# Three pages read straight and turned by TensorE, an exponential as a power on GpSimd, and a residual sum on VectorE

## The diff under test

- Exp(-|gamma|) leaves ScalarE. GpSimd computes the power of e with exponent -|gamma|, ahead of the filling of the blank pages and of the first `with_bias`.
- Pages 0 to 2 are loaded by one plain transfer, turned by six float16 matmuls against a float16 identity, and copied into `xp` by VectorE (pages 0 and 2) and ScalarE (page 1). The matmuls stand behind the unchanged 16 of `stay_awake`. Three transposing transfers bring the other pages. GpSimd makes the float16 identity.
- In layer 3, for the first two pairs, residual plus expert output is summed by GpSimd into `r`, and VectorE adds the adapter's output from PSUM; TensorE's `first_part` and `block3_straight` go for these pairs.
- The means and variances are counted on VectorE's common semaphore.

```diff
-GROUPS = ((0, 1), (1, 3), (3, 7), (7, 13), (13, PAGES))
+HEAD = 3
+
+GROUPS = ((HEAD, 7), (7, 13), (13, PAGES))
...
         rowbase = sb("rowbase", [P, 1])
+        euler = sb("euler", [P, B])
         ones8, minus_half = sb("ones8", [P, 8]), sb("minus_half", [P, 2])
...
         both, x2T, z3, xhat = x_tok, xT, f, x_tok
+        head_at = (PAGES + 2 * B + 1) * P
+        head = w0_flat[:, head_at:head_at + HEAD * P].rearrange("p (j n) -> p j n", n=P)
+        head16 = w0_flat[:, head_at:head_at + HEAD * P].bitcast(F16).rearrange("p (j h n) -> p j h n", j=HEAD, h=2)
+        ident16 = sb("ident16", [P, P], F16)
         adapt, h3 = (w0_flat[0:A3 + 1, (PAGES + i * B) * P:(PAGES + (i + 1) * B) * P].rearrange("a (b n) -> a b n", n=P) for i in range(2))
...
+        head_ps = [bank[i][:, 0:2 * P].rearrange("p (h n) -> p h n", h=2) for i in (0, 7, 3)]
         up_ps, y_ps = [bank[1 + i] for i in range(DEEP)], [bank[4 + i][:, 0:P] for i in range(DEEP)]
...
             sp.wait_ge(S("scattered"), 16 * 2 * B)
+            sp.dma_start(head.bitcast(I32), paged[0:HEAD * P, 0:P].rearrange("(j p) w -> p j w", p=P)).then_inc(S("head_in"), 16)
             for k, (start, end) in enumerate(GROUPS):
...
             g.memset(minus_half[:, :], -0.5).then_inc(S("small"), 1)
+            g.memset(euler[:, :], float(np.e)).then_inc(S("euler"), 1)
             g.memset(ones8[:, :], 1.0).then_inc(S("small"), 1)
...
             pool.wait_ge(S("gam_abs"), 1)
+            pool.wait_ge(S("euler"), 1)
+            g.tensor_tensor(gam_t[:, 1, :], euler[:, :], gam_t[:, 1, :], ALU.pow).then_inc(S("gam_exp"), 1)
             g.memset(blank[:, :, 0:P], 0).then_inc(S("blank"), 1)
...
                 g.tensor_scalar(minus_ident[:, :], ident, -1.0, None, ALU.mult).then_inc(S("idents"), 1)
+                g.tensor_scalar(ident16[:, :], ident, 1.0, None, ALU.mult).then_inc(S("idents"), 1)
                 g.iota(rows[:, :, :, P], [[2 * P, B], [P, 2]], base=0, channel_multiplier=1
...
+            for n in range(2):
+                two = slice(2 * n, 2 * n + 2)
+                pool.wait_ge(S("both"), n + 1)
+                pool.wait_ge(S("x1b"), 2)
+                g.tensor_tensor(r[:, two, :], both[:, two, :], x1[:, two, :], ALU.add).then_inc(S("x2"), 1)
             for n in range(NP):
...
-                act.wait_ge(S("gam_abs"), 1)
-                a.activation(gam_t[:, 1, :], gam_t[:, 1, :], ACT.Exp, scale=-1.0).then_inc(S("gam_exp"), 1)
                 act.wait_ge(S("small"), 9)
...
+            act.wait_ge(S("head_ps"), 2)
+            a.activation(xp[:, :, P:2 * P], head_ps[1], ACT.Copy).then_inc(S("head_act"), 1)
+
             def relu_high(j):
...
                 for b in (2 * g, 2 * g + 1):
-                    ins = a.activation(xhat[:, b, :], pair(4 + g)[:, b % 2, :], ACT.Identity, bias=r3_b[:, b:b + 1], scale=rstd[:, 3, b:b + 1])
+                    ins = a.activation(xhat[:, b, :], r[:, b, :], ACT.Identity, bias=r3_b[:, b:b + 1], scale=rstd[:, 3, b:b + 1])
                 ins.then_inc(S("xhat"), 1)
...
             def step(j):
+                if j in (0, 2):
+                    pe.wait_ge(S("head_dve"), j // 2 + 1)
+                if j == 1:
+                    pe.wait_ge(S("head_act"), 1)
                 for k, (start, _) in enumerate(GROUPS):
...
             pe.wait_ge(S("w_low"), 4 * C)
+            pe.wait_ge(S("idents"), 3)
+            pe.wait_ge(S("x1b"), 2)
+            pe.wait_ge(S("head_in"), 16)
+            for j in range(HEAD):
+                for h in range(2):
+                    ins = mm(head_ps[j][:, h, :], head16[:, j, h, :], ident16[:, :])
+                ins.then_inc(S("head_ps"), 1)
             page_steps(step)
...
             pe.wait_ge(S("adapt"), 1)
-            first_part_turned(0, False)
-            first_part(0, False)
-            for n in (1, 2, 3):
+            for n in range(NP):
                 first_part_turned(n, False)
-                first_part(n, False)
+                if n >= 2:
+                    first_part(n, False)
...
                 for b in range(2):
-                    ins = mm(pair(4 + n)[:, b, :], h3[:, 2 * n + b, :], adapt[:, 2 * n + b, :], start=False, stop=b == 1)
+                    ins = mm(pair(4 + n)[:, b, :], h3[:, 2 * n + b, :], adapt[:, 2 * n + b, :], start=n < 2, stop=n < 2 or b == 1)
                 ins.then_inc(S("o3_ps"), 1)
...
             block3_turn(0)
-            block3_straight(0)
             block3_down(0)
...
             block3_turn(2)
-            block3_straight(1)
             block3_turn(3)
...
                     own("gam_z")
-                    done(v.scalar_tensor_tensor(gam_t[:, 1, :], gam_t[:, 0, :], -1.0, gam_t[:, 0, :], ALU.mult, ALU.max), "gam_abs")
+                    done(v.scalar_tensor_tensor(gam_t[:, 1, :], gam_t[:, 0, :], -1.0, gam_t[:, 0, :], ALU.mult, ALU.min), "gam_abs")
...
                     own(f"st{which}", b + 1)
-                    done(v.bn_aggr(mv[:, which, b, :], stats[:, which, b, :]), f"mv{which}")
+                    kept(v.bn_aggr(mv[:, which, b, :], stats[:, which, b, :]), f"mv{which}")
                 own(f"mv{which}", 2 * n + 2)
...
+            for j in (0, 2):
+                dve.wait_ge(S("head_ps"), j + 1)
+                done(v.tensor_copy(xp[:, :, j * P:(j + 1) * P], head_ps[j]), "head_dve")
             page_steps(step)
...
                 dve.wait_ge(S("o3_ps"), n + 1)
-                moments(3, n, lambda b: pair(4 + n)[:, b % 2, :], EPS3)
+                if n < 2:
+                    two = slice(2 * n, 2 * n + 2)
+                    dve.wait_ge(S("x2"), n + 1)
+                    kept(v.tensor_tensor(r[:, two, :], pair(4 + n), r[:, two, :], ALU.add), "r3")
+                    own("r3", n + 1)
+                moments(3, n, lambda b: r[:, b, :] if n < 2 else pair(4 + n)[:, b % 2, :], EPS3)
```

## What the kernel has to compute

```python
# layer 2: 8 experts, two per token; the style is made of the subject's id
gamma, beta = split(sty); gamma = softplus(gamma) + 1e-8
h = h_norm * gamma + beta
gates, idx = top_k(softmax(h @ router_w), 2); gates = gates / gates.sum()
hid = relu(h @ exp_w1[e] + exp_b1[e])
y = sum over the two picks of gate * (hid @ exp_w2[e] + exp_b2[e])
x = x + y
# layer 3: adapter, then a layer norm
hidden = gelu(x @ down_W.T + down_b)
hidden = hidden @ expert_W[i].T + expert_b[i] + domain_emb[i]
x = layernorm(hidden @ up_W.T + up_b + x) * ln_gamma + ln_beta
```

## Baseline

| what | before |
| --- | --- |
| median of 3 runs (lowest, highest) | 138.62 us (138.32, 138.66) |
| the profiled execution: its time, its span | 138.32 us, 136.5 us |
| mean granted TensorE clock | 0.975 |
| busy share of the span: TensorE, VectorE, ScalarE, GpSimd | 85%, 66%, 51%, 54% |
| a power on GpSimd, 128x2 (L343) | x16, mean 716 ns |
| the first page's first weight load | at 76.13 us |
| the last page's last matmul | about 112.7 us |

### Profiler output for the unedited kernel

One profiled execution on the slowest core, in us unless ns is written; L12 is line 12 of the kernel. 1 busy time (PEld: TensorE's weight loads), 2 busy tenths in 40 slices (PEclk: granted clock), 3 DMA queues, 4 the chain that ended last, 5 costly groups with the idle time before them and its releaser, 6 DMA issues.

```text
span 136.5 us, 3212 instructions
## 1 busy us (share of the span) xinstructions
PE 116.5 (85%) x1071; PEld 89.8 (66%) x1071; DVE 89.4 (66%) x347; ACT 69.3 (51%) x154; POOL 73.7 (54%) x108
## 2 busy tenths in 40 slices
PE   4999889699989988799679979999999989979900
PEld 4878889698968433354123778899999967846500
DVE  1451547869778978787841388888878863243591
ACT  3006449769888597896300156656655551025600
POOL 3008683838772597767770007487788786002280
PEclk9999999999999999999995999999999999999995
DMA  1999999999980123011112699401110110460014
GB/s 42 324 394 333 365 412 393 408 409 369 239 137 7 35 59 119 20 55 43 57 40 40 133 102 162 121 38 43 47 54 38 42 59 38 128 199 5 0 38 115
DMA packets 23457, 19.33 MB, mean 142 GB/s; under 512 B 11329, under 2 KB 20578, under 8 KB 23442
## 3 DMA queue, kind: packets, MB, share of 16 engines
q1 hardware_dynamic: 17362, 15.26, 38.8%
q10 hardware_dynamic: 4832, 1.30, 5.4%
q0 software_dynamic: 1248, 2.57, 5.3%
HBM read 12.99 MB, written 4.63 MB: 129 GB/s over the span
## 4 chain that ended last, share of the span: by engine, by line
PE 29%; DVE 22%; POOL 11%; issue 10%; SPq 10%; DMA 10%; ACT 3%; DVEq 1%; POOLq 0%
PE bank L671 28%; DVE sb_tX L1334 7%; DVE sb_hlo L1339 6%; DMA sb_dt<-in_condB_dt 5%; POOL sb_rstd L343 4%; DMA sb_gb<-returned 3%; SPq L283 3%; SPq L285 3%; SPq L288 2%; POOL paged L404 2%; DMA returned<-sb_w,sb_page_ends 2%; POOL sb_tX L384 2%; SPq L278 1%; POOL paged L430 1%; DVE sb_stats L1107 1%
## 5 line engine op out<-in xcount | busy, mean ns | idle before, releaser
L453 POOL DMA_INDIRECT returned<-sb_w,sb_page_ends x23 | 25.6, 1114 | 18.6 <-ACT sb_w L624 13.1
L618 ACT ACTIVATE sb_hhi<-sb_tX 128x512 f16<-128x512 f32 x23 | 14.5, 631 | 22.7 <-DVE sb_tX L1334 22.6
L1334 DVE SCALAR_TENSOR_TENSOR sb_tX<-bank,sb_side 128x512 f32<-128x512 f32 x23 | 15.9, 692 | 9.7 <-PE bank L671 8.8
L343 POOL TENSOR_TENSOR sb_rstd<-sb_veps,sb_minus_half 128x2 f32<-128x2 f32 x16 | 11.5, 716 | 17.9 <-DVE sb_veps L1114 17.7
L671 PE MATMUL bank<-sb_w_high,sb_hhi 128*128 x92 | 16.8, 221 | 3.1 <-DVE sb_hlo L1339 3.1
L671 PE MATMUL bank<-sb_page_room,sb_w_high 128*128 128x128 f16 x184 | 17.7, 219 | 0.0
L671 PE MATMUL bank<-sb_wraw,sb_ident_split 128*128 128x512 f32 x32 | 16.8, 606 | 0.3 <-ACT sb_w_low L578 0.2
L671 PE MATMUL bank<-sb_w_high,sb_hlo 128*128 x92 | 16.6, 219 | 0.0
L671 PE MATMUL bank<-sb_w_low,sb_hhi 128*128 x92 | 16.6, 219 | 0.0
L671 PE MATMUL bank<-sb_page_room,sb_w_low 128*128 128x128 f16 x92 | 16.5, 219 | 0.0
L1339 DVE SCALAR_TENSOR_TENSOR sb_hlo<-sb_tX,sb_hhi 128x512 f16<-128x512 f32 x23 | 15.7, 682 | 0.1
(11 more groups left out here) (195 smaller groups left out, 261.8 us busy)
## 6 DMA issues: line engine op xcount, KB each, us to landing
sb_w<-in_layer_weights SPq DMA_DIRECT2D x8, 514.0 KB, 6.4
sb_wraw<-in_expert_weights SPq DMA_DIRECT2D x8, 512.0 KB, 10.3
sb_gb<-in_layer_rows SPq DMA_DIRECT2D x8, 192.0 KB, 7.0
paged<-sb_page_room SPq DMA_DIRECT2D x1, 1495.0 KB, 19.8
sb_x_tok<-in_x SPq DMA_DIRECT2D x4, 128.0 KB, 4.3
sb_gb<-returned SPq DMA_DIRECT2D x2, 256.0 KB, 4.6
out<-sb_f SPq DMA_DIRECT2D x4, 128.0 KB, 1.9
returned<-sb_w,sb_page_ends POOLq DMA_INDIRECT x23
```

Source lines behind the costliest of these rows:

```text
L343: g.tensor_tensor(rstd[:, which, two], veps[:, which, two], minus_half[:, :], ALU.pow).then_inc(S(f"rstd{which}"), 1)
L453: g.indirect_dma_start(returned, bass.IndirectOffsetOnAxis(ap=page_ends[:, j, 0:1], axis=0), yrow[:, j, :], None).then_inc(S("returned"), 16)
L618: a.activation(hhi[:, j % DEEP, :, :], hid[:, j % DEEP, :, :], ACT.Relu).then_inc(S("hhi"), 1)
L1334: done(v.scalar_tensor_tensor(hid[:, j % DEEP, :, :], up_ps[j % DEEP][:, :].rearrange("p (c n) -> p c n", c=C), 1.0 / SPLIT, bias.unsqueez ...
```

## On the chip

New time over old: 1.0103, so slower.

The change made the kernel slower. The median of 21 executions is 141.77 us (139.32 to 146.43) against 138.62 us (137.71 to 142.04) before. The ratio is 1.0103, 95% interval 1.0078 to 1.0128, which on 138.62 us is +1.4 us. That ratio leaves out executions more than 1.5% above the fastest of their kernel; the medians hold them too, and for this kernel they are part of the matter.

The account below looks back on a forecast made before the run. It took TensorE's queue of matmuls without use, no transfer, to bound the page start, and the page loop to be a chain of latencies. Front -0.3, pages +0.95 and layer 3 -0.4 gave +0.25 us: 138.9 us, range 137.6 to 139.9.

Parts of the forecast that it names:

- slower as the likelier side: Whole kernel: chances of 0.40 slower, 0.28 within 0.3% and 0.32 faster.
- No transfer bounds where the pages begin, so that one which lands earlier gains nothing.: Page start: 16 matmuls without use, 71.19 to 76.50 us, precede the first page without idle time; earlier landing gains nothing.
- Two matmuls, the step over to VectorE and a copy put the first page 0.95 us later.: Page start: turning matmuls, the hop to VectorE and the copy out of PSUM delay the first page about 0.95 us.
- The page loop passes that on.: Page loop: a chain of latencies at a steady pace, it passes on the first page's delay of about 0.95 us.
- The front comes between -0.75 and +0.4 us, taken as -0.3.: Front: ScalarE loses a 1.28 us table load and Exp, against GpSimd's power of up to 2.2 us; -0.3 us taken.
- Layer 3 gives 0.4 us.: Layer 3: fewer TensorE matmuls for pair 1, earlier moments of pair 2, VectorE's added sums in idle time; -0.4 us.

## Afterwards

### Why the prediction was wrong

The forecast was 138.9 us with 137.6 to 139.9, slower as the likelier side. The side was right, the size was not: +0.25 us forecast, +1.4 us measured by the ratio, and +3.2 us in the medians.

**The main cause of the outcome is the turned pages: 1.4 us.** Take the stretch from shareT's copy, where the output bias can start, to the end of the page loop, and compare traces in which the 16 matmuls without use ahead of the pages took the same time. With pages 0 to 2 turned by TensorE it took 48.54 us in the change and 48.52 us with the turned pages alone, against 47.12 us in the kernel before, and 50.16 us in the change without the power, against 48.76 us with layer 3's part alone: 1.42, 1.40 and 1.40 us more. With the clock full there, it is 1.0 to 1.6 us more. The front adds 0.65 to 0.79 us in the traces with the whole change, and the new layer 3 gives some back at the full clock.

Two things limit this. The price of 1.4 us is against transposed pages that TensorE did not wait for: in the one trace with the power alone it waited 1.69 us for transposed groups, and the same stretch took 48.98 us, longer than with turned pages. And the times of whole executions do not single the pages out. With the turned pages taken out of the change, two executions came to 138.3 us, but the other ten to 139.7 us and more. The change without the power came to a ratio of 1.0049 and the power alone to 1.0076, so by the ratios the power has a share too; where in the kernel it costs time is not settled, as in its own trace the front lost nothing.

Point by point:

- *No transfer bounds where the pages begin, so that one which lands earlier gains nothing.* True of the one trace that the forecast was read from, in which the 16 matmuls without use took 5.31 us with the low clock for a part of them. At the full clock they take 3.63 us, and TensorE waits for rows: 0.68 and 0.90 us for the first transposed page, 1.05 and 1.55 us for the plain transfer. Nor did the plain transfer land earlier: three pages (192 KB) came 2.9 to 3.2 us after their issue, the first transposed page 2.4 to 2.5 us after its own. It buys no time in either state, so the turning and copying come on top.
- *Two matmuls, the step over to VectorE and a copy put the first page 0.95 us later.* Right: 1.04 us.
- *The page loop passes that on.* It added 0.36 us of its own. The loop takes 39.09 to 39.11 us in all five traces with turned pages, 38.73 us in the two with transposed pages in which TensorE waited for none. VectorE's bias passes alternate between 1.34 and 1.68 us apart; with turned pages one pair of early ones is 1.71 and 1.30 us apart, and from there on the steps fall the other way round. Why that start brings it about was not tried.
- *The front comes between -0.75 and +0.4 us, taken as -0.3.* This is the step that failed by most: the front took 0.65 to 0.79 us more, so the term had the wrong sign and was off by about 1 us. The power of eight columns took 1.65 us, inside the forecast's bounds, and the float16 identity 0.52 us in the same queue, which the sum left out. ScalarE lost 1.8 us of start and saved the Exp and its table load of 1.28 us, so it came to its next GELUs no earlier, and no gain was left to carry forward. In the change shareT's copy started 0.79 us later than before; 0.5 of that was there when the power started. With the power alone it started at 68.93 us, before 68.95, so the power itself is nearly taken up. Counted from the start of GpSimd's first work on style's numbers, that copy came after 58.1 to 58.3 us in the traces at full clock with transposed pages and after 58.5 to 58.6 us in those with turned pages; one trace with an early loss of 2.3 us (59.0 us) is left out. So 0.3 us of the front goes with the work for the turned pages, of which the float16 identity is what stands in the front. On the table load: the Trainium skill, "ScalarE: Activation LUTs", section "What ACT_TABLE_LOAD costs", has about 1283 ns for the instruction, and the trace agrees (1.28 us). The Trainium skill, "ScalarE: Activation LUTs", section "Table sets: the hidden batching unit", has one set with both exp and ln; in this kernel, before the change, Exp and Ln each had a load of their own (at 19.86 and 21.43 us), and the trace decides.
- *Layer 3 gives 0.4 us.* About right at the full clock: from the end of the page loop to the first product with ln_gamma the three traces with the new layer 3 and the clock at 1.0 took 13.31, 13.44 and 13.80 us, and the four with the old amount of matmuls 13.74 to 14.19, so the means are 0.5 us apart while the spreads touch. But the forecast held the clock to be given there, and that is the second step that failed. At the low clock the same stretch took 16.3 to 16.7 us, over 2.3 us more than before.

The last point is the second cause, and it is a large part of the medians. Of 53 executions of kernels with the four 128x256 float32 matmuls taken out of layer 3, 17 took 142.7 us or more; of 82 executions of the kernels that had them or had them put back as work without use, one did. Turned pages, which lengthen every execution, do not make that difference: with transposed pages it is 4 of 22 against none of 72, with turned pages 13 of 31 against 1 of 10. The limit of 142.7 us was set afterwards. The three of the 17 that were profiled all had the low clock in layer 3 and turned pages. In each TensorE had been idle 1.3 to 1.5 us before its first matmul of returned rows, where before has 0.44 us. Three others, with transposed pages and an idle time of 1.28, 1.38 and 1.41 us, kept the full clock, so the gap does not bring the fall about each time. That the matmuls were of use to the clock is borne out by the counts and by the run with them put back (six executions, none above 141.5 us); when it falls stays open.

Also open: in the three traces of the change and its variant with the matmuls put back, GpSimd's power starts at 11.11 to 11.24 us, while in six of the other seven traces the instruction at that place starts at 10.3 to 10.8 us. TensorE's early matmuls were slow for longer: its second pair of float32 transposes took 0.52 to 0.63 us, and 0.39 to 0.44 us in those six. No run isolated it, and 0.4 us of the change's loss hangs on it.

### What to carry to other kernels

A transfer that does less work (plain in place of transposing) is only faster if its time from issue to landing is: compare that with rows of the same run before work is added behind it. Where TensorE runs matmuls without use to keep its clock, read the stretch at both clocks, because the bound changes from the queue to the transfer. And matmuls that idle time covers can still be of use: with four of them taken out ahead of a wait, layer 3 was shorter by up to 0.6 us than before in three traces and over 2.3 us longer in the three whose clock fell; 17 of 53 executions were as long as those.

### What the runs showed of the hardware that was not expected

- A power on GpSimd took 716 ns for 128x2 and 1.65 us for 128x8.
- A plain transfer of three pages (192 KB) landed 2.9 to 3.2 us after its issue, a transposing one of a single page 2.4 to 2.5 us after its own.
- The same 16 matmuls of 128x512 in float16 took 3.63, 5.27 to 5.31 and 6.09 us in different executions, by where the granted clock fell and rose.
- Counted from the start of the span, TensorE's float32 transposes went from 0.63 us to 0.39 us a pair at 6.9 us in one trace and still took 0.63 us at 9.95 us in another, while the records give a granted clock of 1.0 for this stretch. The second execution took 2.4 us longer; it had started GpSimd's work on style's numbers 2.3 us later.
- The waits for transposed groups varied from nothing to 1.39 us in kernels whose transfers are the same.
